# Turning B and moving C on TensorE: full 128-row matmuls in place of 32-row tiles

## The chip, the cores and the metric

One Trainium2 chip, all 8 cores. Each core takes one image of the batch; nothing passes between cores. The metric is the device time of the slowest core in microseconds (us). Engines are named as in the profile: PE is TensorE's matmuls and PEld its weight loads, DVE is VectorE, ACT is ScalarE, POOL is GpSimd, SP issues the loads and stores.

## The reference, cut to what matters

Layer 0 is a Mamba-2 style mixer over the 4096 tokens of a 64 x 64 image with 384 channels; layer 1 is a local normalisation by box sums. B and C are 16 channels each, shared by all 12 heads, and come out of the same projection, 3 x 3 convolution and SiLU as the 768 inner channels:

```
zxbcdt = xf @ W_in
z, xBC, dt = ...                                  # 768, 768 + 16 + 16, 12 columns
xBC = silu(conv3x3_depthwise(xBC) + b_conv)
x_inner, B_state, C_state = ...                   # 768, 16, 16
Y_diag = einsum('bclhn,bcshn,bhcls,bcshp->bclhp', C, B, L, X)     # within chunks of 64 tokens
states = einsum('bclhn,bhcl,bclhp->bchpn', B, decay_states, X)    # carried from chunk to chunk
Y_off  = einsum('bclhn,bchpn,bhcl->bclhp', C, states, state_decay_out)
y = layer_norm(Y_diag + Y_off + D * x_inner) * silu(z);  x = x + y @ W_out
x = x + layer1(group_norm(x))
```

B and C are computed with channels on the partitions. The scan needs B with tokens on the partitions ("turned"), and the product of B and C over the 16 channels for each chunk.

## The kernel before

A core walks the image in 8 tiles of 8 image rows (512 tokens), each in 4 sub-tiles of 128 tokens; a sub-tile is two chunks of 64. The order on each engine is written out by hand: `walk_scan` calls each engine's `slot(t, u, i, ...)` for tile t and sub-tile i, 32 times, and semaphores tie the engines together. While tile t is scanned, the convolution of tile t + 1 runs on DVE between the steps of the scan (`CONV_PARTS`), so the last tile has none. After the scan come the group statistics and layer 1, which the change doesn't touch.

B and C of a tile lie in `bc[:, u]` (128 partitions x 128 tokens). Each of its four groups of 32 partitions is one sub-tile: 16 rows of B and 16 of C of its 128 tokens (`Q` = 32). TensorE's instructions at the top of a sub-tile are, in order:

- `move_c` (L549), once per tile, at i = 0: C lies 16 partitions below B, and a matmul needs both on the same partitions. Four matmuls, each over the 32 rows of one group (`tile_position` (32g, 32g)), select C by the constant `c_sel` and write it to `ring[1]`, where B's rows are. ACT copies it to `cz` (`store_c`), which clears the way by `c_stored`.
- six transpositions of the inner channels (L713) into `turned`.
- B's turn (L714): the group's 32 rows of `bc` against the 32 x 32 identity, which puts B and C of the sub-tile with tokens on the partitions into 32 columns of `turned`.
- B times C for the two chunks (L720), again over 32 rows, 64 columns each. It waits for `c_stored` at i = 0 and its end is told by `x_transposed`, on which DVE waits (`bc_m` L1327, `bc_scaled` L1328, `x_dt` L1331).

Then follow the sum of decays (L734), parts of the projections of tile t + 1 (`in_proj` L523), of the gate (`z_proj` L564) and of the output (`out_proj` L577), the turn of scaled C (L745), the state's gain (L753), the turn of the sub-tile before (L586), and the sums into `y_sums`: direct (L681), mixed over heads (L697) and from the state (L688). The last L697 tells `y_summed`, on which DVE's statistics wait (L1372). L697 waits for DVE's `mix` (L1340), L688 for ACT's `state_diag`, L745 for DVE's `x_dt`.

A matmul in float32 is two passes on TensorE, so two loads and two matmuls in the trace; a transposition and a matmul in float32r are one. L549, L714, L720, L681 are float32. A `tile_position` confines an instruction to a block of the array's rows and columns.

Of the kernel before, what the change touches and what calls it, by code (L numbers as in the profile page):

```python
# [33 lines left out]
P = 128  # L34
# [3 lines left out]
HEADS, HD, NS = 12, 64, 16  # L38
# [7 lines left out]
SUBS = TT // P  # L46
# [6 lines left out]
Q = 32  # L53
HB = DI // 2
# [72 lines left out]
def build(nc, A):  # L127
    with ExitStack() as ctx:
        def sb(name, *shape, dtype=F32):
            return ctx.enter_context(nc.sbuf_tensor(name, list(shape), dtype))  # L130

        def sem(name):
            return ctx.enter_context(nc.semaphore(name))
# [12 lines left out]
        chan = sb("chan", P, 2, ZC)  # L146
        d_chan = sb("d_chan", P, ZC)
        d_diag = sb("d_diag", P, ZC, P)
        c_sel = sb("c_sel", P, Q)
        pair_mask = sb("pair_mask", SG, P)  # L150
        gained = sb("gained", SG, 2, SJ, P)
        head_mask = sb("head_mask", SG, SG // NS)
# [5 lines left out]
        ident = sb("ident", P, P)  # L158
# [27 lines left out]
        bc = sb("bc", P, 2, P)  # L186
# [71 lines left out]
        turned = ctx.enter_context(nc.psum_tensor("turned", [P, 2, 512], F32))  # L258
        ring_banks = ctx.enter_context(nc.psum_tensor("ring", [P, 2, 512], F32))
        ring = [ring_banks[:, i] for i in range(2)]  # L260
# [60 lines left out]
        c_moved = sem("c_moved")  # L321
# [164 lines left out]
        def _(e):  # L486
# [57 lines left out]
            def move_c(t, u):  # L544

                e.wait_ge(cs_stored, t * SUBS)
                for g in range(SUBS):
                    own = slice(g * Q, (g + 1) * Q)
                    mm = e.matmul(ring[1][own, 0:P], c_sel[own], bc[own, u], start=True, stop=True, tile_position=(g * Q, g * Q))  # L549
                mm.then_inc(c_moved, 1)  # L550

            def z_proj(t, h, q, outs, halves=(0, 1)):

# [72 lines left out]
            for c in range(XC):  # L626
                bank, at = c // 4, c % 4 * W
                for k in range(KC):
                    mm = e.matmul(y_sums[:, bank, at:at + W], w_xbc[:, k, c * P:(c + 1) * P], xb[:, k, 0:W],
                                  start=(k == 0), stop=(k == KC - 1))  # L630
# [8 lines left out]
            for n, c in enumerate(FIRST_PE):  # L639
# [5 lines left out]
                for tap in range(TAPS):  # L645
                    src = conv_in[:, c, tap // 3:ROWS + tap // 3, tap % 3:tap % 3 + W]
                    mm = e.matmul(turned[:, n], first_diag[:, n, tap], src, start=(tap == 0), stop=(tap == TAPS - 1))
# [5 lines left out]
            def slot(t, u, i, first=False, top=False, left=0):  # L653
                s = t * SUBS + i
                tok = slice(i * P, (i + 1) * P)
                rows = slice(i * Q, (i + 1) * Q)
# [34 lines left out]
                def mixed(h):  # L691

                    for c in range(2):
                        k = (h + c) % 2 * (HEADS // 2) + h // 2
                        own = slice(c * CK, (c + 1) * CK)
                        at = (k % (HEADS // 2)) * HD
                        mm = e.matmul(y_sums[own, k // (HEADS // 2), at:at + HD], mix[own, s % 2, k * CK:(k + 1) * CK],  # L697
                                      x_dt[own, i % 2, k * HD:(k + 1) * HD], start=False,
                                      stop=(h >= HEADS - 2), tile_position=(c * CK, c * CK), skip_group_check=True)
                    return mm  # L700
# [9 lines left out]
                if i == 0:  # L710
                    move_c(t, u)
                for c in range(ZC):
                    e.transpose(turned[:, c // KC, (c % KC) * P:(c % KC + 1) * P], conv_out[:, u, c, tok], ident[:])  # L713
                e.matmul(turned[:, 1, HB:HB + Q], bc[rows, u], ident[rows, rows], start=True, stop=True, tile_position=(i * Q, 0),  # L714
                         skip_group_check=True)
                if i == 0:
                    e.wait_ge(c_stored, t + 1)
                for c in range(2):
                    own = slice(c * CK, (c + 1) * CK)
                    mm = e.matmul(turned[own, 0, HB:HB + CK], bc[rows, u, own], cz[rows, own], start=True, stop=True,  # L720
                                  tile_position=(i * Q, c * CK), skip_group_check=True)
# [10 lines left out]
                for n in range(2):  # L732
                    for part in range(2):
                        mm = e.matmul(ring[n][:, 0:HB], after_r[:], a_tri[:, part, n * HB:(n + 1) * HB], start=(part == 0),  # L734
                                      stop=(part == 1))
# [8 lines left out]
                for j in range(SJ):  # L744
                    mm = e.transpose(turned[0:SG, j, HB:HB + P], bc_scaled[:, 1, j * SG:(j + 1) * SG], ident[:])  # L745
                mm.then_inc(c_transposed, 1)
                e.wait_ge(decay_exps_ready, s + 1)
                for j in range(SJ):
                    for g in range(PAIR_GROUPS):
                        pair = j * PAIR_GROUPS + g  # L750
                        for c in range(2):
                            own = slice(c * CK, (c + 1) * CK)
                            mm = e.matmul(ring[c][g * Q:(g + 1) * Q, j * P:(j + 1) * P], bc_scaled[own, 0, pair * Q:(pair + 1) * Q],  # L753
                                          x_dt[own, i % 2, pair * P:(pair + 1) * P], start=True, stop=True,
                                          tile_position=(c * CK, g * Q), skip_group_check=True)
# [23 lines left out]
                for h in range(2 * HG, HEADS):  # L779
                    mm = mixed(h)  # L780
                mm.then_inc(y_summed, 1)

            walk_scan(slot)
            end = TILES

# [650 lines left out]
def layout(w_in, w_conv, b_conv, dt_bias, a_log, d_param, gamma, beta, w_out):  # L1436

    f = np.float32

    def by_partition(a, k):  # L1440
        return np.ascontiguousarray(np.moveaxis(a.reshape(k, P, *a.shape[1:]), 0, 1))


    taps = w_conv.reshape(TAPS, -1).T
    wc = np.concatenate([taps[0:DI], np.tile(taps[DI:], (SUBS, 1))])
    bc = np.concatenate([b_conv[0:DI], np.tile(b_conv[DI:], SUBS)])
    w_dt = np.zeros((C, Q), f)
    w_dt[:, 0:HEADS] = w_in[:, 2 * DI + 2 * NS:]
    chan = np.stack([gamma.reshape(ZC, P), beta.reshape(ZC, P)])
    k, m = np.arange(P)[:, None], np.arange(P)[None, :]  # L1450
    ch, grp = np.arange(C), np.arange(GROUPS)
    to_group = (ch[:, None] // GC == grp[None, :]).astype(f)
    lo, hi = WIN_W // 2, WIN_W - WIN_W // 2 - 1
    band_w = ((k // W == m // W) & (k >= m - lo) & (k <= m + hi)).astype(f)
    count = band_w.sum(0, keepdims=True)
    lo, hi = WIN_C // 2, WIN_C - WIN_C // 2 - 1
    band = ((ch[:, None] >= ch[None, :] - lo) & (ch[:, None] <= ch[None, :] + hi)).astype(f)
    band_c = np.zeros((P, KC, BANDC), f)
    for n in range(KC):
        band_c[:, n, 0:BAND_HI[n] - BAND_LO[n]] = band[n * P:(n + 1) * P, BAND_LO[n]:BAND_HI[n]]  # L1460
    return {
        "w_xbc": by_partition(w_in[:, DI:2 * DI], KC), "w_bc": by_partition(w_in[:, 2 * DI:2 * DI + Q], KC),  "w_z": by_partition(w_in[:, 0:DI], KC),
        "w_dt": by_partition(w_dt, KC), "w_out": by_partition(w_out, ZC),
        "w_conv": by_partition(wc, XC + 1), "b_conv": by_partition(bc, XC + 1),
        "chan": np.ascontiguousarray(chan.transpose(2, 0, 1)),
        "d_chan": by_partition(np.repeat(d_param, HD), ZC),
        "head_mask": (np.arange(SG)[:, None] // NS == np.arange(SG // NS)[None, :]).astype(f),
        "c_sel": ((k % Q == m[:, 0:Q] + NS) & (m[:, 0:Q] < NS)).astype(f),
        "pair_mask": (k[0:SG] % Q // NS == m // HD).astype(f),
        "dt_bias": np.tile(dt_bias, (P, 1)), "neg_a": np.tile(a_log, (P, 1)),  # L1470
        "upto": ((k <= m) & (k // CK == m // CK)).astype(f), "after": ((k > m) & (k // CK == m // CK)).astype(f),
        "upto_rel": (k % CK <= m[:, 0:CK]).astype(f), "ones": np.stack([np.tile(k // CK == c, (1, SG)) for c in range(2)], 1).astype(f),
        "ident": np.eye(P, dtype=f), "to_group": by_partition(to_group, KC),
        "from_group": np.ascontiguousarray(to_group.T), "band_w": band_w, "band_wn": band_w * count, "band_c": band_c,
    }
# [20 lines left out]
```

## Time and profile before

| what | us |
|---|---|
| median of 3 runs | 936.35 |
| lowest and highest of them | 871.96, 942.36 |
| profiled execution, its own time | 872.95 |
| its span on the slowest core (core 5) | 871.2 |
| spans of the 8 cores | 868.5 to 871.2 |

The span reaches from the first to the last instruction of the slowest core; the execution's time has 1.75 us around it. All durations below come from that one execution, and sums are made against its 872.95. PE, DVE, ACT and POOL stand on the page with their busy share; a busy PE is pipelined, so its records overlap (a matmul of 0.27 us may be followed by the next after 0.11).

### The profile page before, as it was taken

To read this page: it belongs to the slowest core of one execution; us is meant where nothing else is said; L and a number is where in the kernel's file an instruction comes from. 1 tells how busy PE (TensorE), PEld (TensorE's weight loads), DVE (VectorE), ACT (ScalarE), POOL (GpSimd) and SP (SyncE) were. 2 spreads that over 40 slices of the span, in tenths; PEclk is the share of its full clock that TensorE was granted. 3 is DMA by queue.
4 is the path that set the end of the run, shared out by engine and by line. 5 is a ranking of instruction groups with operands and counts; after the bars stand their busy time and mean duration, and the time that the engine had idled before them with its cause. 6 is when DMAs were issued, how large, how long until landed. Compare 5 with 4: busy or idle time off the path is not lost.

```text
span 871.2 us, 17504 instructions; the slowest of 8 cores (868.5 to 871.2 us)
## 1 busy us (share of the span) xinstructions
PE 792.1 (91%) x7008; PEld 644.0 (74%) x7008; DVE 721.2 (83%) x1167; ACT 551.1 (63%) x1023; POOL 222.9 (26%) x214
## 2 busy tenths in 40 slices
PE   0399698999999999999999999999999996799995
PEld 0254477878778777878887787878777885799995
DVE  4689599989989898989898898989896633289896
ACT  0353558686676767586856767665856661387884
POOL 2105621112112221211121122212112200065655
PEclk9999699999999999999999999999999999699999
DMA  8700000000000000000000000000000001011111
GB/s 258 242 1 1 0 2 2 2 20 1 20 1 20 19 1 20 1 20 2 19 2 20 1 19 6 15 19 2 20 1 20 20 1 40 1 56 55 65 56 64
DMA packets 17776, 24.64 MB, mean 28 GB/s; under 512 B 2944, under 2 KB 14240, under 8 KB 17312
## 3 DMA queue, kind: packets, MB, share of 16 engines
q1 hardware_dynamic: 17696, 23.52, 8.4%
q8 instruction: 56, 0.92, 0.5%
q14 instruction: 24, 0.20, 0.1%
HBM read 17.23 MB, written 6.29 MB: 27 GB/s over the span
## 4 chain that ended last, share of the span: by engine, by line
PE 65%; DVE 25%; issue 3%; ACT 2%; DMA 2%; POOL 1%; SPq 1%; DVEq 0%; POOLq 0%; ACTq 0%
PE proj L577 10%; DVE conv_out L1153 9%; PE proj L523 8%; PE proj L564 7%; PE turned L819 5%; PE y_sums L697 5%; DVE bc_acc L1199 4%; PE y_sums L688 4%; PE y_sums L681 4%; PE ring L829 3%; PE y_sums L829 2%; PE turned L586 2%; DMA xb<-in_x 2%; PE proj L510 2%; DVE ln_st L1372 2%
## 5 line engine op out<-in xcount | busy, mean ns | idle before, releaser
L1153 DVE SCALAR_TENSOR_TENSOR conv_out<-conv_in,w_conv,conv_out 128x512 f32<-128x512 f32 x336 | 250.5, 808 | 7.7 <-ACT conv_out L859 7.7
L426 POOL TENSOR_TENSOR ln_rs<-ln_vm,minus_half 128x1 f32<-128x1 f32 x32 | 20.7, 646 | 478.6 <-DVE ln_vm L1380 478.6
L577 PE MATMUL proj<-gate,w_out 128*128 128x256 f32 x540 | 127.2, 385 | 0.3
L577 PEld LDWEIGHTS proj<-gate,w_out 128*128 128x128 f32 x540 | 99.8, 190 | 15.9 <-issue 1.2
L859 ACT ACT_TABLE_LOAD x66 | 84.7, 1283 | 2.5 <-PEq L1488 1.3
L697 PEld LDWEIGHTS y_sums<-x_dt,mix 64*64 64x64 f32 x1536 | 52.2, 134 | 37.3 <-issue 24.1
L859 ACT ACTIVATE gate<-proj 128x512 f32<-128x512 f32 x48 | 28.5, 593 | 78.1 <-PE proj L564 77.7
L859 ACT ACTIVATE y_affine<-turned,chan 128x128 f32<-128x128 f32 x192 | 70.5, 466 | 1.4 <-PE turned L586 1.4
L697 PE MATMUL y_sums<-x_dt,mix 64*64 64x64 f32 x1536 | 65.2, 224 | 6.7 <-DVE mix L1340 6.7
L859 ACT ACTIVATE state_diag<-state 32x512 f32<-32x512 f32 x96 | 60.1, 626 | 3.4 <-DVE state L1348 2.6
L859 ACT ACTIVATE cs<-turned 96x256 f32<-96x256 f32 x32 | 12.2, 380 | 74.5 <-PE turned L745 74.5
L1372 DVE BATCH_NORM_STATS2 ln_st<-y_sums 128x6 f32<-128x384 f32 x64 | 32.8, 553 | 30.0 <-PE y_sums L697 30.0
L564 PE MATMUL proj<-xz_hi,w_z_hi 128*128 128x256 f32 x288 | 55.3, 300 | 0.0
L441 POOL TENSOR_TENSOR a_tri<-a_lo,upto_rel 128x768 fp32r<-128x768 f32 x32 | 54.6, 1707 | 0.0
L441 POOL TENSOR_TENSOR a_tri<-a_hi,upto_rel 128x768 fp32r<-128x768 f32 x32 | 48.3, 1510 | 19.3 <-PE ring L734 19.3
L688 PE MATMUL y_sums<-state_diag,cs 96*64 96x384 f32 x256 | 48.4, 498 | 3.5 <-ACT state_diag L859 3.5
L819 PE MATMUL turned<-xres,conv_out 128*128 128x128 f32 x384 | 49.8, 281 | 0.4 <-ACT conv_out L859 0.4
L564 PE MATMUL proj<-xz_lo,w_z_hi 128*128 128x256 f32 x288 | 49.5, 280 | 0.0
L564 PE MATMUL proj<-xz_hi,w_z_lo 128*128 128x256 f32 x288 | 49.4, 280 | 0.0
L859 ACT ACTIVATE conv_out<-proj 128x384 f32<-128x384 f32 x86 | 36.4, 494 | 20.1 <-PE proj L810 20.1
L681 PEld LDWEIGHTS y_sums<-d_diag,conv_out 128*128 128x128 f32 x384 | 46.9, 192 | 1.8
L681 PE MATMUL y_sums<-d_diag,conv_out 128*128 128x128 f32 x384 | 48.0, 275 | 0.0
(178 smaller groups left out, 1759.3 us busy)
## 6 DMA issues: line engine op xcount, KB each, us to landing
xb<-in_x SPq DMA_DIRECT2D x8, 768.0 KB, 13.1
xres<-in_x SPq DMA_DIRECT2D x16, 384.0 KB, 3.3
out<-gate SPq DMA_DIRECT2D x32, 192.0 KB, 1.9
gate<-in_w_xbc SPq DMA_DIRECT2D x1, 1152.0 KB, 9.8
conv_out<-in_w_z SPq DMA_DIRECT2D x1, 1152.0 KB, 9.1
w_out<-in_w_out SPq DMA_DIRECT2D x1, 1152.0 KB, 12.1
xres<-in_band_c SPq DMA_DIRECT2D x1, 220.5 KB, 2.7
mix<-in_to_group SPq DMA_DIRECT2D x2, 48.0 KB, 7.6
```

Source lines behind the costliest of these rows:

```text
L441: e.tensor_tensor(a_tri[:, part].rearrange("p (h l) -> p h l", h=HEADS), a.unsqueeze(2).to_broadcast([P, HEADS, CK]), upto_rel[:].unsqueez ...
L523: mm = e.matmul(proj_of(tile, c)[:], w[:, k, c * P:(c + 1) * P], x[:, k], start=(n == 0 and k == 0), stop=(n == len(parts) - 1 and k == KC ...
L564: mm = e.matmul(proj[1][:, c * HALF:(c + 1) * HALF], w[:, k, (2 * q + c) * P:(2 * q + c + 1) * P], x[:, k], start=(n == 0 and k == 0), sto ...
L577: mm = e.matmul(proj[1][:, n * HALF:(n + 1) * HALF], w_out[:, k, m * P:(m + 1) * P], gate[:, h, k], start=(k == 0), stop=(k == ZC - 1))
L681: return e.matmul(y_sums[:, c // KC, (c % KC) * P:(c % KC + 1) * P], conv_out[:, u, c, tok], d_diag[:, c], start=(c % KC == 0), stop=False ...
L688: e.matmul(y_sums[own, j, 0:HB], cs[:, j, own], state_diag[:, c, j], start=False, stop=False, tile_position=(0, c * CK), skip_group_check= ...
L697: mm = e.matmul(y_sums[own, k // (HEADS // 2), at:at + HD], mix[own, s % 2, k * CK:(k + 1) * CK], x_dt[own, i % 2, k * HD:(k + 1) * HD], s ...
L819: mm = e.matmul(turned[:, n, k * P:(k + 1) * P], src[:, i % 2, k * P:(k + 1) * P], band, start=True, stop=True)
L829: mm = e.matmul(l1_sums(i)[:, n, BAND_LO[k]:BAND_HI[k]], src[:, i % 2, k * P:(k + 1) * P], band_c[:, k, 0:BAND_HI[k] - BAND_LO[k]], start= ...
L859: return e.activation(out, in_, func, **kw)
L1153: e.scalar_tensor_tensor(out=acc, in0=conv_in[:, c, dy:ROWS + dy, dx:dx + W], scalar=w_conv[:, c, tap:tap + 1], in1=acc, op0=ALU.mult, op1 ...
L1372: e.bn_stats(ln_st[:, n], y_sums[:, n, 0:HB]).then_inc(y_stats, 1)
```

## The change

B's turn takes all 128 rows of `bc[:, u]` and, as moving side, the 32 columns of the 128 x 128 identity that belong to the sub-tile's group. The rows of the other groups meet zeros. It has no `tile_position` any more. C's move becomes one matmul of all 128 rows with `c_sel`, which is now a 128 x 128 matrix with the four selections on its diagonal; the constant in memory grows with it. Outputs, waits and semaphores are the same.

```diff
-        c_sel = sb("c_sel", P, Q)
+        c_sel = sb("c_sel", P, P)
...
                 e.wait_ge(cs_stored, t * SUBS)
-                for g in range(SUBS):
-                    own = slice(g * Q, (g + 1) * Q)
-                    mm = e.matmul(ring[1][own, 0:P], c_sel[own], bc[own, u], start=True, stop=True, tile_position=(g * Q, g * Q))
-                mm.then_inc(c_moved, 1)
+                e.matmul(ring[1][:, 0:P], c_sel[:], bc[:, u], start=True, stop=True).then_inc(c_moved, 1)
...
-                e.matmul(turned[:, 1, HB:HB + Q], bc[rows, u], ident[rows, rows], start=True, stop=True, tile_position=(i * Q, 0),
-                         skip_group_check=True)
+                e.matmul(turned[:, 1, HB:HB + Q], bc[:, u], ident[:, rows], start=True, stop=True, skip_group_check=True)
...
-        "c_sel": ((k % Q == m[:, 0:Q] + NS) & (m[:, 0:Q] < NS)).astype(f),
+        "c_sel": ((k // Q == m // Q) & (k % Q == m % Q + NS) & (m % Q < NS)).astype(f),
```

On TensorE, the top of a tile (here the first) before: the shape is that of the output.

```order
L523 MATMUL proj<-x_hi,w_xbc_lo 128x512 x3
L549 MATMUL ring<-bc,c_sel 32x128 x4
L713 MATMUL turned<-ident,conv_out 128x128 x6
L714 MATMUL turned<-ident,bc 128x32
L720 MATMUL turned<-cz,bc 64x64 x2
L734 MATMUL ring<-a_tri,after_r 128x384 x4
```

And the same place of the changed kernel, whose lines from here on are numbered 2 to 4 lower:

```order
L523 MATMUL proj<-x_hi,w_xbc_lo 128x512 x3
L547 MATMUL ring<-bc,c_sel 128x128
L710 MATMUL turned<-ident,conv_out 128x128 x6
L711 MATMUL turned<-ident,bc 128x32
L716 MATMUL turned<-cz,bc 64x64 x2
L730 MATMUL ring<-a_tri,after_r 128x384 x4
```

Four matmuls of C's move have become one; nothing else has changed its place or its number.

## Rows read from the trace of the kernel before

**Rows 1.** The page: header, busy shares, and what DMA moved in 40 slices.

```profile
span 871.2 us, 17504 instructions; the slowest of 8 cores (868.5 to 871.2 us)
...
PE 792.1 (91%) x7008; PEld 644.0 (74%) x7008; DVE 721.2 (83%) x1167; ACT 551.1 (63%) x1023; POOL 222.9 (26%) x214
...
GB/s 258 242 1 1 0 2 2 2 20 1 20 1 20 19 1 20 1 20 2 19 2 20 1 19 6 15 19 2 20 1 20 20 1 40 1 56 55 65 56 64
```

**Rows 2.** The page: the chain that ended last, share of the span by engine.

```profile
PE 65%; DVE 25%; issue 3%; ACT 2%; DMA 2%; POOL 1%; SPq 1%; DVEq 0%; POOLq 0%; ACTq 0%
```

**Rows 3.** PEld in order of time, second sub-tile of tile 1: start, us, instructions.

```profile
196.65 0.64 PEld L713 LDWEIGHTS turned<-ident,conv_out 128*128 128x128 f32 x6
197.46 0.29 PEld L714 LDWEIGHTS turned<-ident,bc 32*128 32x128 f32 x2 [0.17 <-issue]
197.79 0.19 PEld L720 LDWEIGHTS turned<-cz,bc 32*64 32x64 f32 x4
```

**Rows 4.** PE in order of time, first sub-tile of tile 1.

```profile
178.95 0.42 PE L549 MATMUL ring<-bc,c_sel 32*32 32x128 f32 x8
179.30 0.88 PE L713 MATMUL turned<-ident,conv_out 128*128 128x128 f32 x6
180.11 0.40 PE L714 MATMUL turned<-ident,bc 32*128 32x32 f32 x2
180.44 0.33 PE L720 MATMUL turned<-cz,bc 32*64 32x64 f32 x4
```

**Rows 5.** Two of PE's waits, 178.9 to 660 us: total, times, longest.

```profile
PE y_sums L697 <- DVE mix L1340: 5.7, 6, 0.9
...
PE turned L745 <- DVE x_dt L1331: 1.6, 6, 0.7
```

**Rows 6.** DVE and PE in order of time, tile 1, with idle time before.

```profile
219.75 1.03 DVE L1372 BATCH_NORM_STATS2 ln_st<-y_sums 128x6 f32<-128x384 f32 x2 [2.30 <-PE y_sums L697]
...
229.63 0.68 PE L697 MATMUL y_sums<-x_dt,mix 64*64 64x64 f32 x16 [0.95 <-DVE mix L1340]
...
247.75 0.42 PE L745 MATMUL turned<-ident,bc_scaled 128*96 128x128 f32 x2 [0.16 <-DVE x_dt L1331]
...
259.32 1.03 DVE L1372 BATCH_NORM_STATS2 ln_st<-y_sums 128x6 f32<-128x384 f32 x2 [1.83 <-PE y_sums L697]
...
260.36 0.40 PE L714 MATMUL turned<-ident,bc 32*128 32x32 f32 x2
```

**Rows 7.** The chain that ended last: the only piece not PE's, 657 to 680 us.

```profile
674.97 0.10 issue
```

**Rows 8.** One line's instructions: duration in ns, min/median/max.

```profile
L714 PEld LDWEIGHTS turned<-ident,bc x64: 181/184/332, 100.6 to 703.7; 32*128 32x128 f32 x64
...
L713 PE MATMUL turned<-ident,conv_out x192: 272/273/474, 99.1 to 703.4; 128*128 128x128 f32 x192
```

**Rows 9.** PEld, single loads: last of L713 (rows 3), and L586 into L523.

```profile
197.15 0.14 PEld L713 LDWEIGHTS turned<-ident,conv_out 128*128 128x128 f32 x1
...
187.11 0.14 PEld L586 LDWEIGHTS turned<-ident,y 128*128 128x128 f32 x1
187.22 0.19 PEld L523 LDWEIGHTS proj<-x_hi,w_xbc_hi 128*128 128x128 f32 x1
```

**Rows 10.** ACT's copy to cz and PE behind it, tiles 1, 7 and 0.

```profile
179.44 0.28 ACT L859 ACTIVATE cz<-ring 128x128 f32<-128x128 f32 x1 [0.49 <-PE ring L549]
...
657.84 0.26 ACT L859 ACTIVATE cz<-ring 128x128 f32<-128x128 f32 x1
...
658.44 0.33 PE L720 MATMUL turned<-cz,bc 32*64 32x64 f32 x4
...
103.43 0.48 PE L720 MATMUL turned<-cz,bc 32*64 32x64 f32 x4 [2.18 <-ACT cz L859]
```

**Rows 11.** Readers of the late constant w_z at the start.

```profile
40.88 2.13 ACT L859 ACTIVATE w_z_hi<-conv_out 128x2304 fp32r<-128x2304 f32 x1
...
48.69 2.55 DVE L1239 TENSOR_TENSOR w_z_lo<-conv_out,w_z_hi 128x2304 fp32r<-128x2304 f32 x1
```

## The prediction

> **What bounds the kernel now.** I read the page first. Its header and busy shares [rows 1] show a span of 871.2 us in which TensorE (PE) is busy 91% and VectorE (DVE) 83%. The chain that ended last [rows 2] is PE for 65% and DVE for 25%: the two hand the bound to each other, and a saving on PE counts only in those sub-tiles where PE holds it. The change touches PE alone, so two questions matter: what one edited place costs on PE, and in how many of its executions PE is the bound.
>
> For the first I read PE in order of time around the top of a sub-tile. At the second sub-tile of tile 1 [rows 3] PE goes from six transpositions (L713) to B's turn (L714) and on to the two products of B and C (L720) without waiting for another engine. B's turn begins at 197.46, the products at 197.79. At the tile's first sub-tile [rows 4] C's move (L549) stands ahead of the same sequence.
>
> For the second I read who waits for whom. From the second tile to the seventh PE waits six times for DVE's mix and six times for its x_dt, thus once per tile each [rows 5]. In tile 1, the second, they stand in this order [rows 6]: DVE waits 2.30 us for PE's y_summed at the end of the second sub-tile, then runs on alone; PE waits 0.95 us in the third sub-tile and 0.16 at L745 in the fourth; at the fourth's end DVE waits again, 1.83 us. So from the end of the second sub-tile to x_dt of the fourth DVE is the bound; from there through the fourth and the next tile's first and second it is PE. In the last tile DVE has no convolution to do, and PE is the chain piece after piece, but for the 0.10 us of [rows 7].
>
> **B's turn, 32 executions.** Between two loads of one kind PE needs 0.10 to 0.11 us (six of L713 in 0.64, of which the last takes 0.14 [rows 3]). From the last transposition's load at 197.15 [rows 9] to B's first at 197.46 it is 0.31, and 0.17 of it the load port is idle [rows 3]. That is the step from instructions over all 128 rows into one over 32. Where a plain matmul over all rows follows transpositions there is no such step: L586's last load at 187.11, L523's at 187.22 [rows 9]. The changed turn is of that second kind, so its first load comes 0.20 us earlier. Its two loads have 128 columns as before (recorded with 184 ns over 32 rows [rows 8], 190 for L523 over 128 [rows 9]), its moving side 32 columns as before. The step into the 32-row, 64-column products of L720 stays behind it: today it is a change of shape too, and both loads and that step take 0.33 [rows 3]. Taken as unchanged, the turn saves 0.20. The bound below: if the second new matmul fills the array as long as one with 128 columns, 0.11, and only then a step of today's 0.20 begins, last transposition to products takes 0.11 + 0.11 + 0.20 = 0.42 instead of 0.20 + 0.33 = 0.53, and 0.11 is saved. Between 0.11 and 0.20 I take 0.20, because 32 columns are short beside a load of 0.11.
>
> **C's move, 8 executions.** Four 32-row matmuls, two passes each, now run side by side: L549 starts at 178.95, L713 at 179.30, B's turn at 180.11, 1.16 from move to turn [rows 4]. After: two passes over all rows and six transpositions at 0.11 each, with B's load under the last: 8 x 0.11 = 0.88. Of the 0.28 between them 0.20 is the step already counted; 0.08 is C's own. Bounds: 0 (the transpositions still start 0.35 behind C's first pass) to 0.08; I take 0.08, by the same rows as for B.
> The cover of ScalarE (ACT): it copies C into cz when the move is done, 0.49 after it became free, and ends at 179.72; L720 starts at 180.44 [rows 4, 10]. Of that margin of 0.72 a semaphore takes some 0.10 (as long as PE's issue in [rows 7]). The new move ends about 0.07 later (second pass at 0.22, plus 0.27 [rows 8], against 0.42 [rows 4]), and L720 comes 0.28 earlier: 0.27 of the margin is left. In the last tile cz ends at 658.10 and L720 starts at 658.44 [rows 10], with ACT busy right up to the copy: 0.24 of the 0.28 can be used. If the cover went, each tile would lose what is missing, and DVE's bc_m behind L720 would be late with it. In the first tile PE waits 2.18 us for cz [rows 10]: nothing is gained there.
>
> **The constant c_sel** grows from 16 to 64 KB (128 x 32 to 128 x 128 floats), one load among the late constants. Their reader on ACT, w_z_hi, starts at 40.88 and ends at 43.01; who needs it is DVE's w_z_lo at 48.69, behind other work [rows 11]. 48 KB at the 242 to 258 GB/s of the first two slices [rows 1] are 0.2 us against 5.7 of cover: nothing, or 0.2 if the cover were gone.
>
> **Sum.** First tile: waits for ACT and DVE up to the fourth sub-tile, no gain. Tiles 1 to 6: the first two sub-tiles count, 0.08 + 2 x 0.20 = 0.48 each, 2.9 us in all; the turns of the third and fourth lie ahead of PE's waits, which grow by as much (0.95 to 1.15). Last tile: 0.24 for its first sub-tile and 3 x 0.20, 0.84. Together 3.7 us. The profiled execution took 872.95 us (the span and 1.75 around it): 872.95 - 3.7 = 869.2, 0.4% less. With the turn at 0.11 and C's at nothing: 16 turns x 0.11 = 1.8, 871.2. The profiled execution is close to the lowest of the runs, 871.96; their median, 936.35, is 7.3% above it. My number is for an execution like the profiled one; the forecast carries over as a ratio, 0.996. A measurement of this kernel can tell about 2% from no change, so this gain would not be told.
>
> **Where the Trainium skill says otherwise.** The rows put the gain into the idle 0.17 us ahead of B's loads, not into the matmul. The Trainium skill, "TensorE: Matmul & The Clock Gate", section "Why this matters for your kernels", says that a lone matmul over 32 rows takes as long as one over 128, and that row tiles gain only by running together. By that rule alone B's turn stays as long as it was and C loses its packing: 872.95. The trace agrees for the loads (184 against 190 ns), but adds the step between shapes.
> The same page of the Trainium skill, Part 3, "The mechanism", says that a weight load overlaps a running matmul only where the row groups differ. By it the new load of B could not start under the last transposition. The trace disagrees: L523's load starts 0.11 us after L586's last load [rows 9], and a transposition is recorded with 0.27 [rows 8]. What it would do here is rival 2.
>
> **The rivals.**
> 1. No gain. The step is paid wherever PE leaves the transpositions, or it comes back behind B's turn, 0.20 more ahead of L720. For it: L720 follows a 32-row instruction today and one over 128 rows after, and no row shows so short a matmul ahead of such a step. Against it: L586 into L523 for the one; for the other, that 0.33 already holds a change of shape. Time: 872.95, give or take 1 between executions.
> 2. Slower. B's load waits for the end of the last transposition, 0.27 after its start, where it now starts after 0.20: 0.07 more in 16 turns on the path, 1.1 us. Likewise the first transposition waits for the end of C's second pass, 0.11 + 0.11 + 0.27 = 0.49 after the move's start instead of 0.35: 0.14 in 7 tiles, 1.0. Together 2.1: 875.1 us. It decides from the point where load to load is more than 0.31. Against it: L586 into L523 again.
> 3. Every turn counts, as DVE is no bound in the third and fourth sub-tile: 32 x 0.20 + 8 x 0.08 = 7.0, 865.9 us. Against it: PE's waits, once per tile [rows 5].
> 4. The step isn't taken away because the changed turn keeps its 32-row shape on the chip. The diff gives it all 128 rows and no tile position, so this is small, and in time it is rival 1.
>
> **How the numbers follow.** Forecast, 868 to 871.5: 0.68. Rival 1 (with 4): 0.16. Rival 2: 0.08. Rival 3: 0.05. Anything else, such as another granted clock over a stretch: 0.03. The predicted time is 869.2. The range goes down to rival 3's 866 and up to 874, between rivals 1 and 2, and leaves out about 1 in 10. Faster by over 2% (under 855.5) would take two and a half times rival 3: 0.02. Slower by over 2% (over 890) has no mechanism here but the clock: 0.02. The rest, 0.96, is within 2%.
>
> **What would show it.** Right: no idle time of the load port ahead of B's turn, and 0.11 from load to load; still about 0.33 from the turn's first load to the products; 0.88 from C's move to B's turn instead of 1.16; a steady tile 0.48 shorter than the 80.25 between the B turns at 180.11 and 260.36 [rows 4, 6]; PE's wait for mix about 1.15 instead of 0.95, DVE's 2.30 down to about 1.8. Wrong: 0.2 more between B's turn and the products (rival 1), PE waiting for cz in every tile, or a steady tile as long as before.

## The result, and the profile after

The changed kernel takes 0.9966 of the time of before (95% interval 0.995 to 0.9981). In a later comparison on another chip the ratio was 0.9961 (0.9946 to 0.9977). The prediction had 0.996. The medians of all runs, 869.06 us after (868.32 to 900.31) and 910.96 before (871.96 to 942.36), don't tell this, because in some runs of either kernel a die was granted a lower clock for part of the run, and the ratio, like every time and every tile's length given below, leaves such runs or such cores out. Read against the table's median of 936.35, the 869.2 on record would have promised 7% less; only read against the profiled execution of before, 872.95, as the prediction's text reads it, does it stand. The profiled execution after took 869.06.

The page of the changed kernel: header, busy shares, and the engines' shares of the chain that ended last.

```profile
span 867.3 us, 17408 instructions; the slowest of 8 cores (865.5 to 867.3 us)
...
PE 784.3 (90%) x6960; PEld 644.0 (74%) x6960; DVE 720.8 (83%) x1167; ACT 549.7 (63%) x1023; POOL 225.3 (26%) x214
...
PE 65%; DVE 25%; issue 3%; ACT 2%; DMA 2%; POOL 1%; SPq 1%; DVEq 0%; POOLq 0%; ACTq 0%
```

Against [rows 1, 2] little moves here: PE is busy 7.8 us less and the span is 3.9 us shorter, but the chain is still PE's for 65% and VectorE's for 25%. A gain of 0.4% can't be read from the page, it has to be read where it arises. First the load port (PEld) in time order around B's turn, second sub-tile of tile 1; columns as in [rows 3]: start, us, instructions.

```profile
196.41 0.36 PEld L710 LDWEIGHTS turned<-ident,conv_out 128*128 128x128 f32 x3
196.74 0.30 PEld L711 LDWEIGHTS turned<-ident,bc 128*128 128x128 f32 x2
197.08 0.19 PEld L716 LDWEIGHTS turned<-cz,bc 32*64 32x64 f32 x4
```

The idle 0.17 us ahead of B's first load [rows 3] is gone. Load by load, from the last transposition to B it is 0.11 instead of 0.31, from B's first to its second 0.11 as before, and from there to the products' first 0.23, also as before. The turn is 0.19 to 0.20 shorter. This is so in all sub-tiles but the kernel's first, where PE waits for others.

PE in time order, the top of tile 1 and the top of tile 2, for [rows 4] and the end of [rows 6]:

```profile
178.71 0.49 PE L547 MATMUL ring<-bc,c_sel 128*128 128x128 f32 x2
179.04 0.82 PE L710 MATMUL turned<-ident,conv_out 128*128 128x128 f32 x6
179.69 0.31 PE L711 MATMUL turned<-ident,bc 128*128 128x32 f32 x2
179.93 0.33 PE L716 MATMUL turned<-cz,bc 32*64 32x64 f32 x4
...
228.93 0.68 PE L694 MATMUL y_sums<-x_dt,mix 64*64 64x64 f32 x16 [1.14 <-DVE mix L1336]
...
247.05 0.43 PE L741 MATMUL turned<-ident,bc_scaled 128*96 128x128 f32 x2 [0.58 <-DVE x_dt L1327]
...
258.49 0.49 PE L547 MATMUL ring<-bc,c_sel 128*128 128x128 f32 x2
```

From one C move to the next, 178.71 to 258.49, it is 79.78 us. Before, C's moves were 80.23 to 80.25 apart. This "steady tile" comes out equal to 0.03 us on every core and in tiles 1 to 5, while whole executions differ by 1 to 3 us. It is the measure in all experiments below.

The two waits of VectorE's (DVE) that became shorter are not the one of [rows 6]. Before, in tile 1:

```profile
184.11 3.08 DVE L1153 SCALAR_TENSOR_TENSOR conv_out<-conv_in,w_conv,conv_out 128x512 f32<-128x512 f32 x4 [1.28 <-ACT conv_out L859]
...
208.44 0.76 DVE L1208 TENSOR_TENSOR xb<-proj,xres 128x256 f32<-128x256 f32 x2 [0.83 <-PE proj L577]
```

And after, in the same tile, the same two with the two waits for y_summed:

```profile
183.59 3.09 DVE L1149 SCALAR_TENSOR_TENSOR conv_out<-conv_in,w_conv,conv_out 128x512 f32<-128x512 f32 x4 [1.00 <-ACT conv_out L855]
...
207.72 0.76 DVE L1204 TENSOR_TENSOR xb<-proj,xres 128x256 f32<-128x256 f32 x2 [0.63 <-PE proj L574]
...
219.04 1.03 DVE L1368 BATCH_NORM_STATS2 ln_st<-y_sums 128x6 f32<-128x384 f32 x2 [2.31 <-PE y_sums L694]
...
258.61 1.03 DVE L1368 BATCH_NORM_STATS2 ln_st<-y_sums 128x6 f32<-128x384 f32 x2 [1.83 <-PE y_sums L694]
```

DVE now waits 0.28 less for the first sub-tile's convolution and 0.20 less for the second's projection: together 0.48. Its wait of 2.31 is as long as before (2.30) because both its ends come earlier by the same amount. So the bound through tile 1 is handed to and fro more often than the prediction drew it, but what PE saves in the first two sub-tiles passes on in full.

PE's waits over tiles 1 to 6 say the same on the other side. The row that [rows 5] left out, of before (us in total, times, longest):

```profile
PE y_sums L688 <- ACT state_diag L859: 1.8, 6, 0.3
```

And of the changed kernel, with the two that answer to [rows 5]:

```profile
PE y_sums L694 <- DVE mix L1336: 6.8, 6, 1.1
PE turned L741 <- DVE x_dt L1327: 3.8, 6, 0.9
PE y_sums L685 <- ACT state_diag L855: 0.2, 1, 0.2
```

The wait for mix has grown by 1.1 in total, that for x_dt by 2.2, and that for state_diag has shrunk by 1.6.

By stage (medians over the eight cores, worked out from the traces; tiles are taken from y_summed to y_summed, where the last sub-tile's mix matmuls end, and the first tile from its C move): tiles 1 to 6 take 475.18 us instead of 477.99, so 2.81 less; the last tile 64.24 instead of 64.98, 0.74 less; the first tile 80.15 instead of 80.10. What lies ahead of C's first move is 97.64 instead of 97.38. With the small c_sel it is 97.24 (b_only below), with the large one also 96.92 (c_only), so the larger constant isn't seen; an effect under about 1 us could not be, as the cores of one execution lie up to 3 us apart there (95.67 to 98.57 before).

### The profile page after: what moved, and what is told of

Its sections match the earlier page's. It is cut to its first block, busy times and chain, and to the rows that moved or that the text cites. A ratio compares the mean times of both kernels' runs of the same rounds, so it can differ in the third digit from the quotient of the medians.

```text
span 867.3 us, 17408 instructions; the slowest of 8 cores (865.5 to 867.3 us)
## 1 busy us (share of the span) xinstructions
PE 784.3 (90%) x6960; PEld 644.0 (74%) x6960; DVE 720.8 (83%) x1167; ACT 549.7 (63%) x1023; POOL 225.3 (26%) x214
## 4 chain that ended last, share of the span: by engine, by line
PE 65%; DVE 25%; issue 3%; ACT 2%; DMA 2%; POOL 1%; SPq 1%; DVEq 0%; POOLq 0%; ACTq 0%
PE proj L574 10%; DVE conv_out L1149 9%; PE proj L523 8%; PE proj L561 7%; PE turned L815 5%; PE y_sums L694 5%; DVE bc_acc L1195 4%; PE y_sums L685 4%; PE y_sums L678 4%; PE ring L825 3%; PE y_sums L825 2%; PE turned L583 2%; DMA xb<-in_x 2%; PE proj L510 2%; DVE ln_st L1368 2%
## 5 line engine op out<-in xcount | busy, mean ns | idle before, releaser
L561 PE MATMUL proj<-xz_hi,w_z_hi 128*128 128x256 f32 x288 | 55.2, 300 | 0.0
L561 PE MATMUL proj<-xz_hi,w_z_lo 128*128 128x256 f32 x288 | 49.3, 279 | 0.0
L561 PE MATMUL proj<-xz_lo,w_z_hi 128*128 128x256 f32 x288 | 49.3, 280 | 0.0
```

The source lines that it names most:

```text
L561: mm = e.matmul(proj[1][:, c * HALF:(c + 1) * HALF], w[:, k, (2 * q + c) * P:(2 * q + c + 1) * P], x[:, k], start=(n == 0 and k == 0), sto ...
```

## The experiments

The theory: the saving is a step between shapes of the array. Where consecutive matmuls use tiles of different shape, the next load waits until the old ones have run out. Rivals: the 32-row load or matmul is itself slow; or the gain is in the packing of C; or every turn counts, not only those in the first two sub-tiles.

**B alone.** The old C move with the new turn:

```diff
-        c_sel = sb("c_sel", P, P)
+        c_sel = sb("c_sel", P, Q)
...
-                e.matmul(ring[1][:, 0:P], c_sel[:], bc[:, u], start=True, stop=True).then_inc(c_moved, 1)
+                for g in range(SUBS):
+                    own = slice(g * Q, (g + 1) * Q)
+                    mm = e.matmul(ring[1][own, 0:P], c_sel[own], bc[own, u], start=True, stop=True, tile_position=(g * Q, g * Q))
+                mm.then_inc(c_moved, 1)
```

> B's turn over all 128 rows, C's move as before (four 32-row matmuls). Theory (a change of the array's shape costs until the last matmul in flight is nearly out; B saves one such step per sub-tile): last transposition's load to B's first load 0.11 us instead of 0.31, a steady tile (between the B turns of two tiles' first sub-tiles) 80.25 - 2 x 0.19 = 79.87 us. Rival (all of the gain comes from C, whose four matmuls became one): 80.25, or with the whole gain of the change in C nothing here.

Measured: a steady tile of 79.87, and 870.67 us. The load port, first sub-tile of tile 1, has no idle time ahead of B:

```profile
178.06 0.25 PEld L713 LDWEIGHTS turned<-ident,conv_out 128*128 128x128 f32 x2
178.28 0.30 PEld L714 LDWEIGHTS turned<-ident,bc 128*128 128x128 f32 x2
178.62 0.19 PEld L719 LDWEIGHTS turned<-cz,bc 32*64 32x64 f32 x4
```

B is worth 0.37 of the tile's 0.46, two turns of 0.19.

**C alone.** The new C move with the old turn:

```diff
-                e.matmul(turned[:, 1, HB:HB + Q], bc[:, u], ident[:, rows], start=True, stop=True, skip_group_check=True)
+                e.matmul(turned[:, 1, HB:HB + Q], bc[rows, u], ident[rows, rows], start=True, stop=True, tile_position=(i * Q, 0),
+                         skip_group_check=True)
```

> C's move as one matmul over 128 rows, B's turn as before over 32. Theory: C's move to the first transposition 0.22 instead of 0.35, first transposition to B 0.86 instead of 0.81, so 0.08 us per tile, steady tile 80.17; the step ahead of B stays (0.31 from load to load). Rival (the skill's rule that row tiles gain by running together, so the four were as fast as one): 80.25.

Measured: 80.19, and 871.56 us. C alone gives 0.05, on top of B 0.09. The load port at B's turn, again in the first sub-tile of tile 1, has its idle time back:

```profile
178.98 0.29 PEld L711 LDWEIGHTS turned<-ident,bc 32*128 32x128 f32 x2 [0.17 <-issue]
179.31 0.19 PEld L717 LDWEIGHTS turned<-cz,bc 32*64 32x64 f32 x4
```

So the packing of C is a side matter. The first transposition's load starts 0.22 behind C's first, where it was 0.35, as expected; its matmul is recorded from 0.33 on.

**B over 64 rows.** If 32 rows were slow in themselves, 64 would lie between; if any change of shape costs one step, 64 rows cost the whole of it.

```diff
-                e.matmul(turned[:, 1, HB:HB + Q], bc[:, u], ident[:, rows], start=True, stop=True, skip_group_check=True)
+                half = slice(i // 2 * CK, (i // 2 + 1) * CK)
+                e.matmul(turned[:, 1, HB:HB + Q], bc[half, u], ident[half, rows], start=True, stop=True, tile_position=(i // 2 * CK, 0),
+                         skip_group_check=True)
```

> As the changed kernel, but B's turn over the 64 rows that hold the sub-tile's group, all 128 columns. Theory (it is the change of shape that costs, not how few rows are used): load to load 0.31 again, steady tile 80.17 as with C alone. Rival (what costs grows with the rows left unused): something between, load to load near 0.2, steady tile about 79.95.

Measured: 80.17, and 871.51 us.

```profile
180.05 0.29 PEld L712 LDWEIGHTS turned<-ident,bc 64*128 64x128 f32 x2 [0.17 <-issue]
```

The same 0.17 of idle time as with 32 rows: the step doesn't go by size. In each of the four kernels with a step ahead of B (before, c_only, b_64rows and the next one) B's first load starts 0.07 us before the recorded end of the last transposition; without the step (after, b_only) it starts 0.27 before it. The Trainium skill, "TensorEngine Tiling (Array Packing)", section "Key Properties", says that changing the tiling mode drains the array. The trace agrees.

**B in the products' shape.** The step can't be avoided, since the products behind B have a shape of their own; but it needs to be paid once only. Here B's turn takes the products' shape, two matmuls of 32 rows by 64 columns:

```diff
-                e.matmul(turned[:, 1, HB:HB + Q], bc[:, u], ident[:, rows], start=True, stop=True, skip_group_check=True)
+                for c in range(2):
+                    own = slice(c * CK, (c + 1) * CK)
+                    e.matmul(turned[own, 1, HB:HB + Q], bc[rows, u, own], ident[rows, rows], start=True, stop=True,
+                             tile_position=(i * Q, c * CK), skip_group_check=True)
```

> As the changed kernel, but B's turn as two 32-row, 64-column matmuls in the very shape of the two products behind it. Theory: the step now stands ahead of B (0.31 from load to load) and none ahead of the products; B's two passes take 0.06 each as those of L694 do, so last transposition's load to the products' first load is 0.31 + 0.12 = 0.43 against 0.45 in the changed kernel and 0.64 before; steady tile 79.75. Rival (each instruction in a 32-row tile pays by itself, whatever stands before it): 0.64 or more, steady tile 80.17 or more.

Measured: 79.72, and 867.9 us.

```profile
179.51 0.14 PEld L710 LDWEIGHTS turned<-ident,conv_out 128*128 128x128 f32 x1
179.82 0.19 PEld L713 LDWEIGHTS turned<-ident,bc 32*64 32x64 f32 x4 [0.17 <-issue]
179.93 0.20 PEld L719 LDWEIGHTS turned<-cz,bc 32*64 32x64 f32 x4
```

B steps away from the transpositions as the old turn did (0.31 from load to load), yet the products follow it after 0.11. From the last transposition's load to theirs it is 0.42, against 0.31 + 0.33 before and 0.11 + 0.34 in the changed kernel. This speaks hardest against a slow 32-row matmul: four of them cost less than the two over 128 rows, once they are neighbours of their kind.

**Where does the turn count?** More of the new matmul where DVE holds the bound (third and fourth sub-tile), and the same where PE does (first and second). One more matmul is two passes of 0.11, 0.22 us.

```diff
+                if 0 < t < TILES - 1 and i >= 2:
+                    for _ in range(2):
+                        e.matmul(turned[:, 1, HB:HB + Q], bc[:, u], ident[:, rows], start=True, stop=True, skip_group_check=True)
```

The kernels more_in_34 (as shown), more_in_12 (i < 2) and one_more_in_34 (range(1)) repeat the turn with the same result into the same place.

> The changed kernel with B's turn done three times instead of once in the third and fourth sub-tiles of tiles 1 to 6 (same values written again): 2 x 0.22 = 0.44 us more of TensorE's time in 12 sub-tiles. Theory (VectorE is the bound there): PE's wait for mix falls from 1.13 to about 0.69 and that for x_dt from 0.60 to 0.16, steady tile unchanged at 79.8, time as the changed kernel's, 869. Rival (every turn counts): steady tile 80.67, 5.3 us more, 874.3.

> The same doubling of work in the first and second sub-tiles of tiles 1 to 6. Theory (TensorE is the bound there): steady tile 79.79 + 2 x 0.44 = 80.67, 5.3 us more than the changed kernel, 874.3. Rival (the slack of a tile is shared, and a tile's 1.85 us of PE waiting absorb it): 79.8 and 869.

Measured: 79.97 with two more in the third and fourth, 80.67 to 80.68 with two more in the first and second (874.96 us). The latter is 0.89 longer than 79.78, all four matmuls of it. Of the former's 0.88 only 0.19 is seen (more_in_34 has a tile's length to compare, but no whole time): rival 3 is excluded, but the cover is smaller than the theory had it, which was the two waits of 1.14 and 0.58. PE of more_in_34:

```profile
226.56 0.68 PE L694 MATMUL y_sums<-x_dt,mix 64*64 64x64 f32 x16 [0.88 <-DVE mix L1339]
...
230.75 1.51 PE L685 MATMUL y_sums<-state_diag,cs 96*64 96x384 f32 x8 [0.40 <-ACT state_diag L858]
...
233.65 0.61 PE L714 MATMUL turned<-ident,bc 128*128 128x32 f32 x4
```

Two things stand here. The wait for x_dt in the fourth sub-tile is used up, in part by a wait for ScalarE's state_diag (0.40) that has come in front of it: ScalarE's chain there starts from PE's own results, is delayed along with PE and covers nothing. And the wait for mix is 0.88, where 1.14 less 0.44 would be 0.70: DVE itself brings mix 0.19 later, counted from its statistics of the second sub-tile (9.07 instead of 8.88). GpSimd (POOL) and DVE, third sub-tile of tile 1, in the changed kernel:

```profile
221.41 1.47 POOL L441 TENSOR_TENSOR a_tri<-a_hi,upto_rel 128x768 fp32r<-128x768 f32 x1
222.73 0.75 DVE L1149 SCALAR_TENSOR_TENSOR conv_out<-conv_in,w_conv,conv_out 128x512 f32<-128x512 f32 x1
```

And in more_in_34:

```profile
219.08 1.47 POOL L441 TENSOR_TENSOR a_tri<-a_hi,upto_rel 128x768 fp32r<-128x768 f32 x1 [0.17 <-PE ring L733]
220.17 0.93 DVE L1152 SCALAR_TENSOR_TENSOR conv_out<-conv_in,w_conv,conv_out 128x512 f32<-128x512 f32 x1
```

GpSimd's a_tri now waits for PE's sum of decays, which stands behind the added matmuls. It starts 2.59 us behind DVE's statistics instead of 2.37, and DVE's convolution instruction beside it takes 0.93 instead of 0.74 to 0.75. This is so in all six tiles, and PE's L745 of before, here L744, still starts 0.05 behind the end of DVE's x_dt. So the 0.19 is DVE's, reached by way of GpSimd, and not state_diag's. That GpSimd's instruction is what holds DVE's up is read from these times and not tested by itself. A half dose leaves GpSimd's start where it was.

> B's turn done twice instead of once in the third and fourth sub-tiles of tiles 1 to 6: 0.22 us more in each, half of what more_in_34 added, where 0.88 per tile lengthened the steady tile by 0.19. Theory (VectorE and ScalarE bound these sub-tiles up to a slack, which more_in_34 used up: PE's wait for x_dt went from 0.60 to 0): the wait falls to about 0.25 and the steady tile stays 79.78. Rival (a fixed share of every turn gets through, 0.19 / 0.88): 79.87.

Measured: 79.78 to 79.79, and 869.01 us. PE of one_more_in_34:

```profile
228.73 0.68 PE L694 MATMUL y_sums<-x_dt,mix 64*64 64x64 f32 x16 [0.92 <-DVE mix L1339]
...
232.87 1.51 PE L685 MATMUL y_sums<-state_diag,cs 96*64 96x384 f32 x8 [0.34 <-ACT state_diag L858]
...
246.86 0.42 PE L744 MATMUL turned<-ident,bc_scaled 128*96 128x128 f32 x2 [0.17 <-DVE x_dt L1330]
```

Two added matmuls, 0.44 us, are hidden entirely in the steady tile: the mix wait falls from 1.14 to 0.92 by the first, that for x_dt from 0.58 to 0.17 by the second and what state_diag takes. DVE brings mix 8.88 behind its statistics, as in the changed kernel.

**Fewer steps.** If the step is what costs, then order matters and work doesn't. In products_first, from each tile's second sub-tile on, the products stand ahead of the transpositions, right behind the mix matmuls, which are tiles too:

```diff
                 if i == 0:
+                    turn_x()
+                    turn_b()
                     e.wait_ge(c_stored, t + 1)
...
+                    products().then_inc(x_transposed, 1)
+                else:
+                    products()
+                    turn_x()
+                    turn_b().then_inc(x_transposed, 1)
```

> The changed kernel, and in the second to fourth sub-tile the two products of B and C stand first, behind the 64-row matmuls of the sub-tile before, then the transpositions and B's turn. Theory: the step from 128 rows into the products' shape (0.23 from B's second load) is gone and 0.11 to the next load of 128 rows stands there; 0.12 us less in each. On the path in the second sub-tile of tiles 1 to 6 and three of the last tile: steady tile 79.67, time 9 x 0.12 = 1.1 us less, 867.9. Rival (the products cost the same step ahead of them as the transpositions, and one more behind them): no change, 869.

Measured: 79.67, and 866.80 and 868.38 us. PE of products_first:

```profile
194.44 0.68 PE L694 MATMUL y_sums<-x_dt,mix 64*64 64x64 f32 x16
195.05 0.33 PE L723 MATMUL turned<-cz,bc 32*64 32x64 f32 x4
195.31 0.87 PE L712 MATMUL turned<-ident,conv_out 128*128 128x128 f32 x6
196.02 0.31 PE L717 MATMUL turned<-ident,bc 128*128 128x32 f32 x2
196.16 0.60 PE L561 MATMUL proj<-xz_hi,w_z_hi 128*128 128x256 f32 x3
```

The same instructions in another order, 0.11 less: the transpositions, B and z's projection now follow one another in one shape. In products_first_b_like B's turn, in the products' shape, stands ahead of them:

```diff
                 else:
-                    products()
-                    turn_x()
-                    turn_b().then_inc(x_transposed, 1)
+                    turn_b()
+                    products()
+                    turn_x().then_inc(x_transposed, 1)
```

> As the one before, with B's turn in the products' shape and ahead of them, so that all 32-row work of the second to fourth sub-tile stands together behind the 64-row matmuls. Theory: 0.23 us less than the changed kernel in each such sub-tile and 0.02 in the first; steady tile 79.79 - 0.25 = 79.54, time 9 x 0.23 + 7 x 0.02 = 2.2 us less, 866.8. Rival as before: no change, 869.

> products_first_b_like once more, timed on this chip: steady tile 79.53, 2.2 us less than the changed kernel, ratio to the kernel before 0.993 to 0.994.

Measured: 79.53 both times, and in five executions of the second 867.19 to 868.83 us, ratio to the kernel of before 0.9942 (0.9928 to 0.9957).

```profile
196.57 0.30 PE L719 MATMUL turned<-ident,bc 32*64 32x32 f32 x4
196.71 0.31 PE L726 MATMUL turned<-cz,bc 32*64 32x64 f32 x4
196.95 0.77 PE L712 MATMUL turned<-ident,conv_out 128*128 128x128 f32 x5
```

**C's move earlier.** It still breaks the first sub-tile's order. In c_early it goes into the fourth sub-tile of the tile before, where its copy to cz has time, so that the first sub-tile can begin with B and the products too; ScalarE's copy goes ahead of its table load:

```diff
+                if i == SUBS - 1 and left:
+                    e.wait_ge(silu_done, (t + 1) * SILUS_PER_TILE + XC - 1)
+                    e.wait_ge(state_gain, s + 1)
+                    e.matmul(ring[1][:, 0:P], c_sel[:], bc[:, 1 - u], start=True, stop=True).then_inc(c_moved, 1)
```

> All of it together: as products_first_b_like, and C's move of the next tile stands in the fourth sub-tile, between matmuls over 128 rows (behind the output projection) where it costs two passes and no change of shape; so the first sub-tile too can begin with B's turn and the products, and ScalarE copies C ahead of its table load. Theory: 0.25 us less than products_first_b_like in each first sub-tile but the first tile's; steady tile 79.53 - 0.25 = 79.28, 7 x 0.25 = 1.8 us, 865.1. Rival (C's move now waits for the SiLU of B and C, which ScalarE ends just before, and holds the fourth sub-tile up): steady tile 79.5 or more.

> The changed kernel once more, for its time beside that of the kernel before on the same chip: steady tile 79.78 as in its first profile against 80.24; ratio of the times 0.996 to 0.997.

Measured for c_early: 79.28, and 867.45 to 867.88 us in all six executions, ratio 0.9938 (0.9924 to 0.9951). Measured for the changed kernel on the same chip: 79.78, and 868.94 to 870.99, ratio 0.9961 (0.9946 to 0.9977). PE of c_early, fourth sub-tile and the top of the next tile:

```profile
176.89 0.38 PE L796 MATMUL ring<-bc,c_sel 128*128 128x128 f32 x2
...
179.25 0.30 PE L719 MATMUL turned<-ident,bc 32*64 32x32 f32 x4
179.39 0.31 PE L726 MATMUL turned<-cz,bc 32*64 32x64 f32 x4
```

This version has the shortest tile of the study, as expected to the last digit. Its whole time did not come out (865.1 expected), and it isn't told apart from that of pf_b_like_again. Part is lost in the scan. From tile 1 on it is 536.4 us, against 537.5 for pf_b_like_again and 539.4 for the changed kernel: 1.0 less than the former, where 1.8 was expected. Tiles 1 to 5 are 0.25 shorter each, but the last tile only 0.06, and tile 6 is 0.29 longer. There the fourth sub-tile has

```profile
649.49 0.49 PE L796 MATMUL ring<-bc,c_sel 128*128 128x128 f32 x2 [0.54 <-ACT bc L881]
```

C's move waits 0.54 us for the SiLU of B and C: the rival that this run's expectation named, true ahead of the last tile and in no steady one. The rest is lost behind the scan, 150.2 to 151.2 us (150.7 in the median of the cores), against 149.0 to 150.9 (149.7) for pf_b_like_again and 148.9 to 150.4 for the changed kernel; the last section says what the traces show of it.

## Why the prediction was right on the step between shapes, and which steps failed

The cost of an edited place and the sub-tiles that count were as predicted: a scan shorter by 3.55 us of 3.7, a ratio of 0.9966 and 0.9961 for 0.996. Three steps failed. The way by which the saving passes DVE was drawn wrong (its wait of 2.30 stayed, two others shrank). The last tile's term was mis-sized (0.74 for 0.84). And the base of the sum doesn't carry the time: 869.2 was reckoned from one profiled execution, 872.95, so as a time beside the table's median of 936.35 it says 7.2% less, where 0.34% was measured; only the ratio carries over.

- **B's turn.** 0.19 for 0.20, no idle time ahead of it, 0.11 from load to load, 0.34 from its first load to the products. Shown by b_only and b_64rows. Of the bounds 0.11 and 0.20 the choice of the upper one held: the step ahead of the products didn't grow (0.23 from load to load in both kernels).
- **C's move.** 0.87 from C's move to B's turn, from load to load, for 0.88 (B's first matmul is recorded from 0.98 on). C's own part is 0.09 on top of B's where 0.08 was said. Alone it is 0.05: in c_only the first sub-tile is 0.09 shorter, but the second, in which nothing was changed, 0.03 longer. Why stays open.
- **Which turns count.** The first two sub-tiles of tiles 1 to 6: 0.46 to 0.47 in tiles 1 to 5, 0.52 in tile 6 and 2.81 in all, for 0.48 and 2.9. That the others don't count is shown by one_more_in_34; the first two do by more_in_12.
- **How the gain gets through DVE.** This step failed. The prediction had DVE's wait of 2.30 at the end of the second sub-tile fall to 1.8. It stayed at 2.31, and the 0.48 came out of two waits ahead of it that the prediction hadn't listed, for the convolution's ScalarE copy and for z's projection. The sum wasn't touched, since it depended only on who is the bound.
- **PE's waits.** That for mix grew to 1.14, for 1.15. That for x_dt grew from 0.16 to 0.58, by twice the turn's 0.2, as the wait for state_diag, 0.3 in each tile before, is gone in all but one. Counting two waits a tile left out this third one, which is small but moves against the others. In more_in_34 it is back (0.40).
- **The last tile.** This term was mis-sized, 0.74 for 0.84. By sub-tile it is 0.31, 0.20, 0.04 and 0.19, for 0.24 and three times 0.20. The first gained 0.07 more than was said: L716 starts 0.08 behind the end of the copy to cz and as far behind C's move (1.21) as in tile 1, so the cover just sufficed. In the third PE isn't the bound, where the prediction had called its chain unbroken. There z's projection (L561) starts 0.15 behind the end of a DVE addition (L1204), which frees the tile it writes. Before it was 0.23 behind that end, so 0.08 could be saved at this place and no more. With a still shorter top the wait shows, here in pf_b_like_again:

```profile
685.16 0.59 PE L561 MATMUL proj<-xz_hi,w_z_hi 128*128 128x256 f32 x3 [0.17 <-DVE xb L1224]
```

  The third sub-tile takes 13.13 to 13.20 us in all these kernels, before included.
- **The constant and the cover of cz.** No cost was seen of either, as predicted.
- **The rivals.** 1 and 4 (no gain) are excluded by the steady tile. 2 (slower) is excluded by 0.11 from load to load under a transposition recorded with 0.27. The Trainium skill, "TensorE: Matmul & The Clock Gate", Part 3, "The mechanism", says that a weight load overlaps a running matmul only where the row groups differ, which the prediction weighed; the trace disagrees, and the measurement decides. 3 (every turn) is excluded by the tile's 0.46 instead of 0.88, and by one_more_in_34. The Trainium skill, "TensorE: Matmul & The Clock Gate", "Why this matters for your kernels", says that a lone matmul over 32 rows takes as long as one over 128. The trace bears this out for the loads (184 against 190 ns), and b_like_products shows that beyond it the neighbours count.

## What to carry to other kernels

Count the changes of array shape in TensorE's order, not only the instructions: here each cost 0.1 to 0.2 us after matmuls of 0.11, and putting work of one shape together (79.78 to 79.28 a tile) saved as much again as the change itself. Multiply such a saving only by those places where the engine holds the bound, and test the cover with a half dose and a full one, for it is smaller than the waits look: part of a wait may hang on the engine's own earlier results, and a delay may reach the bounding engine by way of a third (0.19 of 0.88 here, though the waits were 1.14 and 0.58). Where the whole time scatters by more than the effect, compare the period of a steady tile; here it is equal to 0.03 us from core to core.

## What was not expected of the hardware

**The time behind the scan moves with the granted clock.** The code from the scan's end on is the same in all kernels. It takes 147.5 to 151.3 us, and this goes by how long PE is granted the lower of its two levels, 1.2 instead of 2.4 GHz, around the group statistics (about 720 to 760 us, where PE has gaps) and at the very end. Worked out from the granted clock of each core: 20 us at the lower level go with 147.5, 23 with 149.0 to 149.3, 28.5 with 150.1 to 150.4, 33 with 151.0 to 151.3. A core of the changed kernel (changed_again); columns: stretch, its us, busy us and instructions of PE, PEld, DVE, ACT and POOL, granted clock, DMA share, GB/s:

```profile
720.00:760.00 40.00, 27.41 (x195) 25.96 (x194) 14.93 (x28) 13.89 (x32) 4.03 (x5) 0.79 0.09 27
```

And one of c_early:

```profile
720.00:760.00 40.00, 30.04 (x200) 28.83 (x201) 16.14 (x28) 12.67 (x28) 4.86 (x5) 0.70 0.09 27
```

A granted share of 0.79 over 40 us is 17 us at the lower level, 0.70 is 24. The two cores spend 149.0 and 151.0 us behind the scan. What decides which one a core gets isn't settled: one execution has cores of both kinds, and cores of products_first_b_like had the shortest, 147.5. It isn't the new code as such, since b_only, slower in the scan, has 149.4 to 151.3 too. For a gain of 1 us in the scan it means that the end may take it back, or double it.

**A step between shapes is not one price.** Into B from six transpositions it adds 0.20 to the 0.11 from load to load; out of the short matmuls of B into the products 0.23 stand between the loads, for a matmul over all rows and one over 32 alike. In both, the next load starts 0.07 before the recorded end of the old shape's last matmul. So what is waited for seems to be the rest of that matmul, and it fits that a short matmul, as the last of its shape, makes the step cheaper; no kernel here tried this by itself.
